# A post-norm decoder stack on one core: row constants, normalising and router sums of the last stage moved into the loop before it

**Profiler page.** The page is one execution under the profiler, slowest core; times in us unless marked ns, Lnnn a source line. Parts: engine busy times, 40 slices in busy tenths (PEclk is TensorE's granted clock), DMA queues, the critical chain, the costliest instruction groups (busy, mean ns, idle before and its releaser), DMA issues. The chain is left out here.

```text
span 2233.3 us, 52645 instructions
## 1 busy us (share of the span) xinstructions
PE 1994.2 (89%) x18311; PEld 1415.0 (63%) x18311; DVE 1424.3 (64%) x2843; ACT 1104.0 (49%) x2055; POOL 793.1 (36%) x744
## 2 busy tenths in 40 slices
PE   6999969999979999999997999989999999944663
PEld 5999837666754444444445764458888888843552
DVE  3777769999954455445536964446666666666665
ACT  3666648888853333333335633345555555551223
POOL 1111146666633333333333420024444444443020
PEclk7999969999989999999999989999999999975766
DMA  7112220000004111021100007742322222210002
GB/s 273 29 28 38 48 66 10 7 7 8 4 1 159 76 76 76 38 76 76 76 39 1 0 35 303 306 142 85 88 83 82 82 82 82 82 55 19 1 1 76
DMA packets 124772, 157.25 MB, mean 70 GB/s; under 512 B 6604, under 2 KB 112076, under 8 KB 114636
## 3 DMA queue, kind: packets, MB, share of 16 engines
q1 hardware_dynamic: 124124, 155.73, 21.5%
q10 hardware_dynamic: 576, 0.59, 0.1%
HBM read 107.26 MB, written 49.05 MB: 70 GB/s over the span
## 5 line engine op out<-in xcount | busy, mean ns | idle before, releaser
L1454 POOL TENSOR_TENSOR e_pn<-e_p,e_rc 128x1232 f32<-128x1232 f32 x64 | 219.4, 3428 | 229.7 <-DVE e_rc L1682 229.7
L824 POOL TENSOR_TENSOR c_gu<-c_tb,c_sg 128x512 f32<-128x512 f32 x128 | 162.1, 1267 | 330.9 <-PE c_ps_y L869 166.3
L958 ACT ACTIVATE c_sg<-c_ps_a 128x512 f32<-128x512 f32 x160 | 95.6, 597 | 239.1 <-PE c_ps_b L854 238.9
L1607 ACT ACTIVATE EW<-e_ps 128x512 f32<-128x512 f32 (+1 forms) x192 | 99.9, 522 | 166.9 <-PE e_ps L1528 166.9
L1679 DVE TENSOR_REDUCE e_rs<-e_p 128x16 f32<-128x1232 f32 x64 | 91.9, 1436 | 134.1 <-ACT e_p L1600 134.1
L1539 PE MATMUL e_ps<-e_vo,EW 128*128 128x128 f32 x1280 | 173.8, 275 | 2.8 <-DVE X L1687 1.8
L645 ACT ACTIVATE b_pT<-b_ps_t 77x512 f32<-77x512 f32 x256 | 145.0, 591 | 60.7 <-PE b_ps_t L577 55.9
L1508 PE MATMUL e_ps<-cT,e_g 128*128 (+1 forms) x1024 | 166.8, 296 | 5.2 <-ACT EW L1594 5.2
L853 PE MATMUL c_ps_a<-c_h,w_c_w 128*128 128x512 f32 x320 | 166.9, 603 | 0.0
L854 PE MATMUL c_ps_b<-c_h,w_c_w 128*128 128x512 f32 x320 | 164.3, 595 | 0.0
L869 PE MATMUL c_ps_y<-c_gu,w_c_w 128*128 128x512 f32 x320 | 163.3, 592 | 0.5 <-POOL c_gu L824 0.5
(11 more groups left out here) (382 smaller groups left out, 4338.3 us busy)
## 6 DMA issues: line engine op xcount, KB each, us to landing
e_vo<-vo_dram SPq DMA_DIRECT2D x64, 640.0 KB, 4.5
vo_dram<-e_vb SPq DMA_DIRECT2D x38, 1024.0 KB, 3.9
c_cb<-cb_dram SPq DMA_DIRECT2D x32, 1024.0 KB, 5.5
out_dram<-X SPq DMA_DIRECT2D x8, 512.0 KB, 4.5
sums_dram<-a_xa SPq DMA_DIRECT2D x14, 256.0 KB, 3.6
X<-sums_dram SPq DMA_DIRECT2D x7, 512.0 KB
CTX<-ctx_dram SPq DMA_DIRECT2D x1, 2464.0 KB
b_ct<-ctxT_dram SPq DMA_DIRECT2D x32, 77.0 KB, 1.9
```

What stands on the lines that cost most here:

```text
L824: nc.gpsimd.tensor_tensor(gu[:, i % GR, :], tb[:, i % 2, :], sg[:, q, :], ALU.mult).then_inc(gp_sb, 1)
L1454: nc.gpsimd.tensor_tensor(pn[:, s % 2, 0:SC, :], p[:, s % 2].rearrange("p h k -> p k h"), rc[:, s % 2].unsqueeze(1).to_broadcast([S, SC, H ...
```

**Starting point.**

| | us |
|---|---|
| median of 3 runs (lowest, highest) | 2235.29 (2226.53, 2237.1) |
| the profiled execution's own time | 2235.13 |
| its span | 2233.3 |
| TensorE, busy from 1480 to 1960 us (480 us of the loop) | 471.33, at a granted clock of 1.00 |
| VectorE, ScalarE and GpSimd, busy in the same 480 us | 322.83, 248.31, 226.27 |
| TensorE, busy from 2006 to 2015 us | 0.00 |
| normalising in the last stage: L2068 on ScalarE, L1876 on VectorE | 15.5 and 12.1 |
| router products and sums: L1839 on GpSimd, L1882 and L1873 on VectorE | 11.7, 3.7 and 9.6 |
| adding the router's bias, L1889 on VectorE | 6.51 |
| the two fills with zeros, L1841 and L1842 on GpSimd | 3.94 each |

**Task.**

```python
x = _layernorm(x + _L1_xattn_ref(x, ctx_1024, ctx_1024, Wq, Wk, Wv, Wo))   # 16 heads, 77 keys
x = _layernorm(x + _L1_ffn_ref(x, attention_mask, position_ids, router_w, router_b, ...))

def _layernorm(x, axis=-1, eps=1e-05):
    m = jnp.mean(x, axis=axis, keepdims=True)
    v = jnp.var(x, axis=axis, keepdims=True)
    return (x - m) / jnp.sqrt(v + eps)

# the head of _L1_ffn_ref: 16 of the 128 rows of each batch are picked by a router
weights = (x @ router_w)[..., 0] + router_b[0]
topv, topi = jax.lax.top_k(weights, k)                 # k = 16
sel_mask = (weights > topv[:, -1][:, None])
sel_idx = jnp.sort(topi[:, :k - 1], axis=1)
x_sel, w_sel = x[bidx, sel_idx], weights[bidx, sel_idx]
# attention and feed-forward on the picked rows alone; the result times w_sel is put in their place
```

**Change tried.** The statistics of each four finished batches are turned into means and deviations inside the loop of the cross attention (`constants` on VectorE and a square root on ScalarE in every fourth step). The four batches are normalised in the next step (`apply`), multiplied by the router's weights in the one after it (`weigh`) and summed in the third (`tally`), all on VectorE. The block of row constants, and the normalising and the router sums at the head of the last stage, go. The two buffers that GpSimd filled with zeros are now filled by ScalarE, as a copy of the identity times 0. The loop's pipeline is four steps longer behind, and its first 12 steps are unrolled instead of 8.

```diff
+def row_variance(dve, vec, sem, at, ready, stats, mean, d, v, w):
+
+
+    me, cve, mo, cvo = (stats[:, :, k] for k in (1, 2, 4, 5))
+    vec.tensor_tensor(mean, me, mo, ALU.add).then_inc(sem, 1)
+    vec.tensor_tensor(d, me, mo, ALU.subtract).then_inc(sem, 1)
+    vec.tensor_tensor(v, cve, cvo, ALU.add).then_inc(sem, 1)
+    dve.wait_ge(sem, at(2))
+    vec.tensor_tensor(w, d, d, ALU.mult).then_inc(sem, 1)
+    vec.tensor_scalar(mean, mean, 0.5, None, ALU.mult).then_inc(sem, 1)
+    dve.wait_ge(sem, at(4))
+    vec.scalar_tensor_tensor(out=d, in0=w, scalar=D / 4, in1=v, op0=ALU.mult, op1=ALU.add).then_inc(sem, 3)
+    dve.wait_ge(sem, at(8))
+    vec.tensor_scalar(v, d, 1.0 / D, EPS, ALU.mult, ALU.add).then_inc(ready, 4)
...
-    plan = Steps(N, 4, 3, 4, unroll=4)
+    plan = Steps(N, 4, 7, 8, unroll=4)
...
+        fd, fv, fw, fs = (f.sb(n, [S, 4]) for n in ("fd", "fv", "fw", "fs"))
+        router, routerb, prod = f.sb("router", [S, D]), f.sb("routerb", [S, 1]), f.sb("prod", [S, 4, D])
...
+            sp.dma_start(router[:], dram["f_router"].broadcast_to([S, D])).then_inc(router_in, 16)
+            sp.dma_start(routerb[:], dram["f_routerb"].broadcast_to([S, 1])).then_inc(router_in, 16)
...
+                if s == 3 and plan.has(n - 7):
+                    done(act, fv_sb, n - 4)
+                    nc.scalar.activation(fs[:], fv[:], ACT.Sqrt).then_inc(fs_sb, 4)
...
+            dve.wait_ge(router_in, 32)
...
+            def constants(n):
+                done(dve, st_sb, n - 4)
+                four = bass.ds(n - 7, 4)
+                row_variance(dve, nc.vector, fc_sb, lambda k: 2 * n + (k - 14), fv_sb, st.STATS[:, four, :], st.MEAN[:, four],
+                             fd[:], fv[:], fw[:])
+
+            def apply(n):
+                done(dve, fs_sb, n + 3)
+                nc.vector.reciprocal(st.RSTD[:, bass.ds(n, 4)], fs[:]).then_inc(fr_sb, 4)
+                done(dve, fr_sb, n + 3)
+                for b in range(4):
+                    nc.vector.tensor_scalar(st.X[:, n + b, :], st.X[:, n + b, :], st.MEAN[:, bass.ds(n + b, 1)],
+                                            st.RSTD[:, bass.ds(n + b, 1)], ALU.subtract, ALU.mult).then_inc(fx_sb, 1)
+
+            def weigh(n):
+                done(dve, fx_sb, n + 3)
+                nc.vector.tensor_tensor(prod[:], st.X[:, bass.ds(n, 4), :], router[:].unsqueeze(1).to_broadcast([S, 4, D]),
+                                        ALU.mult).then_inc(fp_sb, 4)
+
+            def tally(n):
+                done(dve, fp_sb, n + 3)
+                nc.vector.tensor_reduce(st.WT[:, bass.ds(n, 4)], prod[:], AX.X, ALU.add).then_inc(ft_sb, 1)
...
+                if s == 3 and plan.has(n - 7):
+                    constants(n)
+                if s == 0 and plan.has(n - 8):
+                    apply(n - 8)
+                if s == 1 and plan.has(n - 9):
+                    weigh(n - 9)
+                if s == 2 and plan.has(n - 10):
+                    tally(n - 10)
             plan.run(dve, step)
-            done(dve, st_sb, N - 1)
+            dve.wait_ge(ft_sb, N // 4)
+            nc.vector.tensor_scalar(st.WT[:], st.WT[:], routerb[:], None, ALU.add)
...
-        first, items = [], []
+        items = []
         for name, ap in dram.items():
-            if name.startswith("f_"):
+            if name.startswith("f_") and "router" not in name:
                 shape = list(ap.shape)
                 if name in SPREAD:
                     shape[0] = 128
                 w[name[2:]] = t = f.sb("w" + name, shape, ap.dtype)
-                (first if "router" in name else items).append((t[:], ap.broadcast_to(shape) if name in SPREAD else ap))
+                items.append((t[:], ap.broadcast_to(shape) if name in SPREAD else ap))
...
-            for dst, src in first:
-                sp.dma_start(dst, src).then_inc(router_in, 16)
             for dst, src in items:
                 sp.dma_start(dst, src).then_inc(landed, 16)
...
-            pool.wait_ge(router_in, 16 * len(first))
-            for c in range(CHUNKS):
-                if c not in BY_VECTOR:
-                    pool.wait_ge(low, LOW * (c + 1))
-                    pool.wait_ge(high, (CW - LOW) * (c + 1))
-                    nc.gpsimd.tensor_tensor(prod[:, c], st.X[:, CW * c:CW * c + CW, :],
-                                            w["router"][:].unsqueeze(1).to_broadcast([S, CW, D]), ALU.mult).then_inc(others, 1)
-            nc.gpsimd.memset(GM[:], 0.0).then_inc(zeroed, 1)
-            nc.gpsimd.memset(qM[:], 0.0).then_inc(zeroed, 1)
...
-            def router_sum(c):
-                if c in BY_VECTOR:
-                    dve.wait_ge(mine, BY_VECTOR.index(c) + 1)
-                else:
-                    dve.wait_ge(others, len([i for i in range(c + 1) if i not in BY_VECTOR]))
-                vec.tensor_reduce(wt[:, CW * c:CW * c + CW], prod[:, c], AX.X, ALU.add).then_inc(wsum, 1)
-            for c in range(CHUNKS):
-                for b in range(CW * c, CW * c + LOW):
-                    vec.tensor_scalar(st.X[:, b, :], st.X[:, b, :], st.MEAN[:, b:b + 1], st.RSTD[:, b:b + 1],
-                                      ALU.subtract, ALU.mult).then_inc(low, 1)
-                if c in BY_VECTOR:
-                    dve.wait_ge(router_in, 16 * len(first))
-                    dve.wait_ge(low, LOW * (c + 1))
-                    dve.wait_ge(high, (CW - LOW) * (c + 1))
-                    vec.tensor_tensor(prod[:, c], st.X[:, CW * c:CW * c + CW, :],
-                                      w["router"][:].unsqueeze(1).to_broadcast([S, CW, D]), ALU.mult).then_inc(mine, 1)
-                if c >= 2:
-                    router_sum(c - 2)
-            router_sum(CHUNKS - 2)
-            router_sum(CHUNKS - 1)
-            dve.wait_ge(wsum, CHUNKS)
-            vec.tensor_scalar(wt[:], wt[:], w["routerb"][:], None, ALU.add).then_inc(w_sb, 1)
...
-            for c in range(CHUNKS):
-                for b in range(CW * c + LOW, CW * c + CW):
-                    nc.scalar.activation(st.X[:, b, :], st.X[:, b, :], ACT.Identity, scale=st.RSTD[:, b:b + 1],
-                                         bias=st.SHIFT[:, b:b + 1]).then_inc(high, 1)
+            for t in (GM, qM):
+                nc.scalar.activation(t[:].rearrange("p s g (a c) -> p (s g a) c", c=128),
+                                     ident[:].unsqueeze(1).to_broadcast([128, 2 * PG * BD // 128, 128]), ACT.Copy, scale=0.0).then_inc(zeroed, 1)
             act.wait_ge(ang_sb, 1)
             nc.scalar.activation(cs[:], turns[:].rearrange("p h k i -> p (h k i)"), ACT.Sin).then_inc(act1, 1)
...
-            pe.wait_ge(w_sb, 1)
             nc.tensor.transpose(ps[0:B, 0, 0, 0:S], wt[:], ident[:]).then_inc(pe1, 1)
...
-        norm_rows(nc, st, "norm_f")
         phase_f(nc, st, dram)
         norm_rows(nc, st, "norm_out")
         store_normed(nc, st, out)
```

More of the change, by code:

```diff
@@ L1415, in phase_e @@
             "rs_sb", "rc_sb", "pn_sb", "t_ps", "t_sb", "y_ps", "r_sb", "st_sb")
+        (router_in, fc_sb, fv_sb, fs_sb, fr_sb, fx_sb, fp_sb, ft_sb) = f.sems("router_in", "fc_sb", "fv_sb", "fs_sb", "fr_sb", "fx_sb",
+                                                                              "fp_sb", "ft_sb")
         vo_in = f.sems("vo_in0", "vo_in1", "vo_in2", "vo_in3")
@@ L1726, in phase_f @@
     BD = NB * (R + K16)
-    CHUNKS = 8
-    CW, LOW = B // CHUNKS, 3
-    BY_VECTOR = (0, 3, 6)
     with ExitStack() as ctx:
@@ L1739, in phase_f @@
                 w[name[2:]] = t = f.sb("w" + name, shape, ap.dtype)
-                (first if "router" in name else items).append((t[:], ap.broadcast_to(shape) if name in SPREAD else ap))
+                items.append((t[:], ap.broadcast_to(shape) if name in SPREAD else ap))
         scratch = dram["scratch"]
-        wt = f.sb("wt", [S, B])
+        wt = st.WT
         ident = st.ident
@@ L1791, in phase_f @@
         x2 = f.sb("x2", [R, 2, PG, D])
-        prod = kM[:].rearrange("p s g b h k -> p (s g b h k)").rearrange("p (c b d) -> p c b d", c=CHUNKS, d=D)
         ps = f.ps("ps", [128, 2, 4, 512])
-        (router_in, landed, zeroed, v1, pe1, act1, pk_sb, pk_out, pk_in, g_sb, mt_ps, mt_sb, w_sb, ang_sb,
-         low, high, mine, others, wsum,
+        (landed, zeroed, v1, pe1, act1, pk_sb, pk_out, pk_in, g_sb, mt_ps, mt_sb, ang_sb,
          gm_sb, ga_ps, xs_sb, sel_sb, ms_sb, std_sb, rs_sb, hn_sb, ht_ps, ht_sb, qkv_ps, v_sb, ro, qk_sb, qkT_ps, qT_sb,
@@ L1800, in phase_f @@
          r_sb, st_sb) = f.sems(
-            "router_in", "landed", "zeroed", "v1", "pe1", "act1", "pk_sb", "pk_out", "pk_in", "g_sb", "mt_ps", "mt_sb", "w_sb", "ang_sb",
-            "low", "high", "mine", "others", "wsum",
+            "landed", "zeroed", "v1", "pe1", "act1", "pk_sb", "pk_out", "pk_in", "g_sb", "mt_ps", "mt_sb", "ang_sb",
             "gm_sb", "ga_ps", "xs_sb", "sel_sb", "ms_sb", "std_sb", "rs_sb", "hn_sb", "ht_ps", "ht_sb", "qkv_ps", "v_sb", "ro",
@@ L2405, in __init__ @@
         self.SHIFT = sb("SHIFT", [S, B])
```

(1 more changed line is left out.)

**Forecast.** TensorE was taken to bound the cross-attention loop, and serial work the 48.6 us behind it. A gain of 24 to 26 us there, less 3 us in the loop, gave 22 us less: 2213 us, range 2203 to 2227.

**After the run.** Faster: a run takes 1.0% less time than it did.

| | before | after |
|---|---|---|
| median, us (lowest to highest of 6 runs each) | 2232.5 (2226.53 to 2237.1) | 2208.96 (2206.39 to 2211.11) |
| ratio, with its 95% interval | | 0.9895 (0.988 to 0.991) |
| span of the profiled execution | 2233.3 | 2209.2 |

The kernel is 23.5 us faster. The span of the two profiled executions fell by 24.1 us, and the two traces say where. Four marks cut each of them into five stretches; all are starts or ends of single rows.

A forecast was written before the change was run, and what follows sets the result against it.

The forecast's parts named there:

- What bounds the loop: Cross-attention loop: TensorE is the limit, busy 471 of 480 us; VectorE waits about 2.1 us a batch, ScalarE about 2.6.
- VectorE's new work: Cross-attention loop: every fourth batch gets about 1.6 us more on VectorE.
- The price of the loads in the loop: Cross-attention loop: two table loads and a root, mostly absorbed, cost TensorE 0.2 us for each of 16 groups, 3 us.
- the way to slower: Loop: table loads and root, 2.8 us a group, aren't absorbed; 45 us lost, 2255 us; chance of slower 0.06.
- The work behind the loop: After the loop: a drain for the last four batches, small VectorE operations, table load, root and the rest, 6 us.
- The hand-over to the last stage: Serial stretch after the loop: passing to the next block takes 2.6 us.
- The wait laid bare: Serial stretch: issuing 15 weight loads, about 7.5 us, on the packed top-16's queue, hiding 2.9 us of search.
- The transfers: Serial stretch, before mask G: two packed transfers take 5.9 us; weights still landing add 1 to 3 us.
- The fills: Serial stretch: bias add's 6.5 us beside GpSimd's fills goes; ScalarE's two fills, 4.8 us each, end before the mask.
- the loop's give-back: Cross-attention loop: 3 us of the gain is given back, 0.2 us of TensorE for each of 16 groups.
- the gain of the serial stretch: From the last statistics to mask G, 48.6 us before: serial work removed, less what replaces it, gains 24 to 26 us.
- the net of 22: Whole kernel: the serial stretch's gain less the loop's 3 us leaves 22 us less, 2213 us.

**Why the prediction was right.**

The prediction was 2213 us, 22 us less; 2208.96 us were measured, 23.5 us less (ratio 0.988 to 0.991 of the time before). The main cause is that VectorE's row constants, normalising and router sums left a stretch in which every engine waited for the next step, and went into a loop that TensorE bounds and in which VectorE and ScalarE were waiting. From the last statistics of the loop to the first matmul of X with GM, the tile that is built from the mask, the stretch fell from 55.5 to 28.7 us, 26.8 us less. The loop, from the fifth batch's scores to the last, gave 4.2 us of that back, so the change itself is worth 22.5 us in the two traces. The rest of the 24.1 us between their spans is no step of the sum: 1.0 us more at the loop's end and 1.5 us less in the loop's third batch went with TensorE's granted clock, which differs between executions of one kernel, and another 1.1 us less lies in stretches that the change doesn't touch. The row constants and the normalising were not put back by themselves; their share is read from the traces.

- **What bounds the loop.** It was read as TensorE's, with about 2 us a batch of waiting on VectorE and on ScalarE. That held: VectorE's busy time from 1480 to 1960 us rose from 322.8 to 366.6 us and ScalarE's from 248.3 to 288.7, while the loop from the fifth scores to the last grew from 461.9 to 466.1 us only. With the square root replaced by a copy, and all of VectorE's new work kept, the loop took 461.9 us again; with the root kept and the router's products and sums taken out of the loop, it stayed at 466.1. So VectorE's work is free there, and the root with its table loads costs all of the 4.2 us. VectorE's new work was put at 1.6 us in every fourth batch; it is close to 4 us a turn of four batches (eight small operations 1.3, four normalisations 1.1, the product 0.7 and the sum 0.7), spread over the four. The sum had no term for it, and it cost nothing.
- **The price of the loads in the loop** was put at 0.2 us a turn of four batches, 3 us in all, by the right route: the load ahead of the exponential makes that late, and the next batch takes most of it up. It was 0.31 us a turn, 4.2 us in all. The 2.8 us a turn of the way to slower didn't come, as one load falls into ScalarE's wait for transposes, which is 1.36 us behind the root and was 2.87 at the same place before. The Trainium skill ("ScalarE: Activation LUTs", section "What ACT_TABLE_LOAD costs") gives 1283 ns for a load and another 1380 for a drain with each switch; the trace has 1.28 us for the load, with ScalarE's operation before it ending 0.02 us ahead of the load and the root starting 1.29 us after the load began, so here no drain shows.
- **The work behind the loop** for the last four batches was put at 6 us and was 5.0: no exponential follows the root of the last but one group, so the last one needs no load. The hand-over to the last stage was put at 2.6 us and was 2.5.
- **The wait laid bare.** That the packed top-16 has to wait behind the issue of 15 weight loads was foreseen, with 7.5 us; it was 7.0 (the trace before has 7.1 for the same 15), of which 4.2 came on top of the search that it hides. With four loads issued first and eleven behind the packed transfers, the store left 2.8 us after the transposing of the router's sums and not 7.0, and the first matmul of X with GM came 4.9 us earlier. With the router sums back at the head of the last stage the wait went too: the stretch was 14.0 us longer than with the change, and the kernel took 2227.75 us.
- **The transfers** were put at 5.9 us and 1 to 3 more; they took 7.3. In the five traces with weight loads issued shortly before or behind them they took 6.6 to 8.1 us, in the three without 5.9 to 6.4.
- **The fills.** The bias add's 6.5 us were read as a hold-up by GpSimd's fills. With the fills moved alone, in the kernel before, the add took 0.26 us and the kernel 2225.95 us, a ratio of 0.9966 (0.9954 to 0.9979): 6.3 us up to the transposing, 5.8 to the first matmul of X with GM. So about a quarter of what the change gains could have been had by its smallest part. In the changed kernel, with the fills given back to GpSimd, the store left 1.0 us later after the transposing and the first matmul of X with GM no later than in the scatter of the unaltered one, since the 5.2 us that the fills hold up there lie nearly all under the issue of the loads; that part of the change and the rest don't add up. On ScalarE a fill took 4.0 us (put at 4.8), and the sine was done at 2007.2 us, ahead of the mask at 2009.4, as foreseen.

The terms that were sized worst are the loop's give-back, 4.2 us against 3, and the gain of the serial stretch, 26.8 against 24 to 26; the two errors run against each other, and that the net of 22 lies so near the 22.5 of the traces is in part luck. What remains open is the whole time to better than some microseconds: the stretches that the change touches repeat within 1 us, while the medians of the changed kernel in two sets of runs lay 23.5 and 26.8 us under that of the kernel before (2208.96 and 2206.69 us), and single runs of one set spread over 12 us. No stretch of a trace accounts for what the medians gain above the 22.5 us.

**What to carry to other kernels.**

Row work that stands alone between two stages can go into the loop ahead of it when that loop's bound is another engine: price it by the wait that it falls into, batch by batch, and not by its busy time. Count then what the removed work had been hiding, here the issue of 15 loads on the queue that the next result needs. Urgent transfers can go ahead of loads that are wanted later; here that shortened the stretch by 4.9 us, which the median didn't show. A VectorE operation that takes long on a small tile while GpSimd runs may be held up by it, and moving GpSimd's work is a cheap thing to try alone first.

**What the runs showed of the hardware.**

- GpSimd's fills of SBUF held up some VectorE operations and not others. In the kernel before, a bias add (tensor_scalar, 128x64) took 6.51 us and ended with the second of two fills, and 0.26 us with the fills on ScalarE; a sum of 128x1024 beside the first fill took 1.22 us, where one alone takes 1.21. In the changed kernel with its fills back on GpSimd, a copy and a cast of 64x16 took 1.60 and 3.87 us, also until a fill had ended, where they take 0.15 and 0.17; the searches for the largest values and their places ran beside the first fill at 0.27 to 0.29 us each. The bias add's hold-up lasted through the start of the second fill, so the waiting VectorE operation didn't get in between. The Trainium skill ("SBUF — State Buffer", section "Who interferes with whom") says that copy, cast and tensor_scalar can take the port pair that VectorE shares with GpSimd, and that the later one is blocked for the whole instruction. The traces agree for these three.

```profile
2017.61 6.51 DVE L1889 TENSOR_SCALAR mod_wt<-mod_wt,mod_wf_routerb 128x64 f32<-128x64 f32 x1
2020.13 3.94 POOL L1842 MEMSET mod_qM<- 128x4608 f32 x1
```

- Something like it at the loop's end of the changed kernel: four normalisations beside a GpSimd multiplication took 3.73 us, and 1.11 us without one. There VectorE had time, and nothing waited for it.

```profile
1978.35 3.38 POOL L1476 TENSOR_TENSOR e_pn<-e_p,e_rc 128x1232 f32<-128x1232 f32 x1 [2.88 <-DVE e_rc L1709]
...
1978.85 3.73 DVE L1729 TENSOR_SCALAR X<-X,MEAN,RSTD 128x128 f32<-128x128 f32 x4
```

- At the loop's end TensorE's granted clock fell in some executions and not in others of the same work. The windows view has 4.5 us there, first of the changed kernel, then of the one with the router sums back; columns are the window, its length, busy time of TensorE, its weight loads, VectorE, ScalarE and GpSimd, the granted clock, the DMA share and GB/s.

```profile
1977.72:1982.22 4.50, 3.56 (x18) 3.59 (x19) 4.39 (x8) 1.65 (x5) 3.38 (x1) 0.63 0.02 5
```

```profile
1978.20:1982.70 4.50, 3.12 (x26) 2.97 (x27) 4.39 (x8) 1.65 (x5) 3.39 (x1) 1.00 0.02 4
```

With a mean of 0.63 of full speed, a mixture of the two levels (1.2 and 2.4 GHz), the stretch from the last scores to the last statistics took 17.8 us; at 1.00 it took 16.84 to 16.85, in the kernel before and in four of the edited ones, two of which have all of the root's table loads. In both executions TensorE had been at 1.00 ahead of it, and had just waited 1.90 us for ScalarE, which was loading the table of the root. That is the 1.0 us by which this stretch was longer after the change. The clock fell there in three of the five executions with that load and in none of the three without it, where TensorE waits 1.75 us at this place. So the load by itself costs nothing there (16.84 to 16.85 us at 1.00); whether it makes the fall more likely is open. The loop's third batch scattered likewise behind a wait of 1.60 us: 7.73 us at 1.00 in four of the six executions with the changed loop, 9.2 to 9.3 us at 0.82 to 0.83 in the other two and in both with the loop before. Whether the loop has a part in that is open.
